# Decoder layer in split fp32 products: filler, value products and decoding reordered at the start and in head 0

### Which function is being tuned?

```python
x = x + attn(layernorm(x), Wq, Wk, Wv, Wo)              # 16 heads of 128, rotary embedding, causal
x = x + xattn(layernorm(x), ctx, Wq, bq, Wk, bk)        # softmax(query @ key.T) of ctx, 512 x 512
x = x + ffn(layernorm(x), gate, up, down)               # 4096 wide, tanh gelu, weights in 4-bit codes
# attn, for each head:
q, k = rope(x @ Wq), rope(x @ Wk)
scores = where(causal, NEG_INF, q @ k.T * scale)
ctx = softmax(scores) @ (x @ Wv)                        # then ctx @ Wo
```

### What was edited?

It halves the filler products ahead of the first query; moves the first of four chunks of value tile 1 ahead of the transposes of the others' tokens; moves the low part of value tile 0 of the first group on VectorE from before the rotary tables to after the query's and keys' low parts; in head 0 has VectorE mask the scores before it separates the codes; and in head 0 puts the contexts between the third and the fourth chunk of the value tile. The lists of ScalarE and GpSimd are not changed.

```diff
-FIRST_WAIT = 18
+FIRST_WAIT = 9
 # TensorE
-            def values(g, t):
+            def values(g, t, chunks=range(KC)):
...
-                for c in range(KC):
+                for c in chunks:
...
-                last.then_inc(s_v, 1)
+                if KC - 1 in chunks:
+                    last.then_inc(s_v, 1)
...
             first_query()
             first_keys(False)
             values(0, 0)
+            values(0, 1, range(1))
             transpose_x(2)
             transpose_x(3)
-            values(0, 1)
+            values(0, 1, range(1, KC))
             rows_of_roots()
             first_keys(True)
...
                 transpose_probs(s)
-                if s in VALUES:
+                if s == 0:
+                    values(*VALUES[s], range(KC - 1))
+                    contexts(s)
+                    values(*VALUES[s], range(KC - 1, KC))
+                elif s in VALUES:
                     values(*VALUES[s])
                     contexts(s)
-                    for t in range(QT if s > 0 else 0):
+                    for t in range(QT):
                         output_tile(s - 1, t, s)
 # VectorE
             lo_of_x(2)
             lo_of_x(3)
-            lo_of_values(0, 0)
             dve.wait_ge(s_rope, 16)
...
             lo_of_qk(0, 0)
             lo_of_qk(0, 1)
+            lo_of_values(0, 0)
             dve.wait_ge(s_mask, 16)
...
-                if s < DECODED_IN_HEADS:
+                if 0 < s < DECODED_IN_HEADS:
                     separate(s)
                 mask_and_maxima(s)
+                if s == 0:
+                    separate(s)
                 if s < DECODED_IN_HEADS:
                     combine(s)
```

### Where does the old version spend its time?

The page is one execution under the profiler, slowest core; times in us unless marked ns, Lnnn a source line. Parts: engine busy times, 40 slices in busy tenths (PEclk is TensorE's granted clock), DMA queues, the critical chain, the costliest instruction groups (busy, mean ns, idle before and its releaser), DMA issues.

```text
span 363.3 us, 6054 instructions; the slowest of 8 cores (363.3 to 364.0 us)
## 1 busy us (share of the span) xinstructions
PE 351.2 (97%) x2178; PEld 310.6 (86%) x2178; DVE 314.2 (86%) x640; ACT 197.2 (54%) x346; POOL 79.2 (22%) x53
## 2 busy tenths in 40 slices
PE   8999899999999999999999798899999999999996
PEld 8988788888888888887776578899999999999995
DVE  5989889788797877878678898999999999999953
ACT  3448655766557665566676623565444444555520
POOL 0055345533355412442554000000000000000000
PEclk9999999999999999999999999999999999999999
DMA  7995554437642264321110000001011100000001
GB/s 195 296 272 115 152 135 97 103 81 137 172 131 71 53 185 110 108 81 31 51 60 0 1 2 26 33 29 31 30 44 41 35 29 31 29 31 0 2 0 58
DMA packets 13852, 28.03 MB, mean 77 GB/s; under 512 B 1664, under 2 KB 4480, under 8 KB 13824
## 3 DMA queue, kind: packets, MB, share of 16 engines
q1 hardware_dynamic: 13824, 27.66, 28.1%
HBM read 27.13 MB, written 0.52 MB: 76 GB/s over the span
## 4 chain that ended last, share of the span: by engine, by line
PE 86%; DVE 9%; issue 2%; ACT 2%; POOL 0%; DVEq 0%; POOLq 0%; ACTq 0%
PE bank L408 24%; PE bank L410 23%; PE bank L409 23%; PE bank L570 2%; PE bank L488 2%; PE bank L531 2%; PE bank L512 2%; PE bank L515 2%; PE bank L513 2%; DVE w_f L1058 1%; DVE w_lo L1064 1%; PE bank L546 1%; DVE ln_stats L898 1%; PE bank L526 1%; PE bank L536 1%
## 5 line engine op out<-in xcount | busy, mean ns | idle before, releaser
L408 PE MATMUL bank<-xT,w_hi 128*128 128x256 f32 x252 | 70.9, 281 | 0.0
L410 PE MATMUL bank<-xT,w_lo 128*128 128x256 f32 x252 | 70.9, 281 | 0.0
L409 PE MATMUL bank<-xT,w_hi 128*128 128x256 f32 x252 | 70.8, 281 | 0.0
L710 ACT ACTIVATE w_hi<-w_f 128x1024 fp32r<-128x1024 f32 x48 | 50.5, 1056 | 28.6 <-DVE w_f L1058 27.7
L374 POOL TENSOR_TENSOR wh_lo<-wqk_raw,wh_hi 128x1024 fp32r<-128x1024 f32 x15 | 36.0, 2399 | 106.8 <-ACT wh_hi L710 106.8
L1064 DVE TENSOR_TENSOR w_lo<-w_f,w_hi 128x1024 fp32r<-128x1024 f32 x45 | 53.7, 1220 | 0.3 <-ACT w_hi L710 0.3
L409 PEld LDWEIGHTS bank<-xT,w_hi 128*128 128x128 f32 x252 | 47.6, 189 | 0.5
L408 PEld LDWEIGHTS bank<-xT,w_hi 128*128 128x128 f32 x252 | 47.5, 189 | 0.5
L410 PEld LDWEIGHTS bank<-xT,w_lo 128*128 128x128 f32 x252 | 47.5, 189 | 0.0
L408 PE MATMUL bank<-xT,wh_hi 128*128 128x256 f32 (+1 forms) x132 | 44.5, 337 | 0.0
L410 PE MATMUL bank<-xT,wh_lo 128*128 128x256 f32 (+1 forms) x132 | 44.0, 333 | 0.0
(11 more groups left out here) (129 smaller groups left out, 813.2 us busy)
## 6 DMA issues: line engine op xcount, KB each, us to landing
wqk_raw<-wqk_in SPq DMA_DIRECT2D x16, 512.0 KB, 3.7
wv_raw<-wv_in SPq DMA_DIRECT2D x16, 256.0 KB, 6.9
wo_raw<-wo_in SPq DMA_DIRECT2D x16, 256.0 KB, 4.4
scales_gu<-scales_gu_in SPq DMA_DIRECT2D x16, 256.0 KB, 3.2
packed<-codes_in SPq DMA_DIRECT2D x16, 192.0 KB, 5.4
x<-x_in SPq DMA_DIRECT2D x2, 256.0 KB, 3.2
x_others<-x_in SPq DMA_DIRECT2D x2, 256.0 KB, 8.4
rope_t<-rope_in SPq DMA_DIRECT2D x1, 512.0 KB, 9.0
```

The source lines that it names most:

```text
L408: pe.matmul(dst, hi, rhi, start=first, stop=False)
L409: pe.matmul(dst, hi, rlo, start=False, stop=False)
L410: return pe.matmul(dst, lo, rhi, start=False, stop=last)
L710: act.activation(dst, src, ACT.Copy).then_inc(done, 1)
```

### What were the times without the change?

| | before |
|---|---|
| median of 3 runs | 367.23 us (366.58 to 382.18) |
| the profiled execution: its own time, its span | 366.53 us, 363.3 us |
| TensorE busy | 351.2 us, 97% |
| VectorE busy | 314.2 us, 86% |
| ScalarE busy | 197.2 us, 54% |
| GpSimd busy | 79.2 us, 22% |
| granted clock of TensorE, every slice | full |

### What happened to the run time?

Run time stayed within half a per cent, up by 0.44%.

| | before | after |
|---|---|---|
| median of 11 runs | 367.29 us | 368.85 us |
| ratio, 95% interval | | 1.0044 [1.0031, 1.0057] |
| profiled execution: time, span of the slowest core | 366.53, 364.0 us | 368.28, 366.0 us |
| spans of the eight cores | 363.3 to 364.0 us | 364.0 to 366.0 us |
| mean granted clock of the eight cores | 0.999 to 1.000 | 0.994 to 0.995 on six, 0.999 and 1.000 on two |

The ratio is worth 1.6 us [1.1, 2.1]. It leaves out the runs in which a die was disturbed; the medians of all 11 runs happen to say the same.

The account below looks back on a forecast made before the run. TensorE, busy for 97% of the span, was taken to bound the kernel. A gain of 1.4 us up to head 0's scores would be spent by head 1's, with 0.2 us lost: 367.4 us, between 366.0 and 368.7 us.

Parts of the forecast that it names:

- the sum: Up to the scores of head 1: the early gain of 1.4 us is spent, with 0.2 us lost.
- the first query would start 1.5 us earlier: Kernel start: nine fewer fillers save 2.1 us, but the query waits for its weights' low part until about 9.9 us.
- this gain would not last through head 0: VectorE in head 0: no idle time, inverse sums 0 to 0.8 us earlier, probabilities' low part ends at about 37 us.
- 2.1 us with hand-overs: Before head 1's scores: tile copy 0.69 us, its low part 0.75, context's low part 0.43, all bare; 1.15 us was covered before.
- the scores of head 1 would start 0.3 us later: End of head 0: last value chunk at about 38.0 us, then 2.1 us bare, so start at about 40.1 us against 39.78.
- what less filler at the start would do: Strongest slower case: clock falls over some 8 us of products, taking twice as long, for 375 us; over 2% slower, chance 0.02.

### Why was the prediction wrong?

The kernel became slower by 0.44%, 368.85 us against 367.29. The main cause is the last chunk of the value tile behind the contexts of head 0. ScalarE and VectorE still took the tile's copy and low part ahead of the context's, so TensorE stood idle for 1.99 us ahead of the scores of head 1, on every core; on six of eight cores its granted clock then fell from 1.00 to 0.50 (1.2 GHz instead of 2.4) until about 44.5 us, which made head 1 take 12.85 us instead of 11.31. With the idle time filled with products that nobody needs, and nothing else changed, the clock held on all eight cores, head 1 took 11.31 us, and the kernel took 1.0009 of the time of the kernel before (in a later series, taken to be on a second chip; the changed kernel took 1.0044 on the first).

- The forecast was 367.4 us, no change that can be measured, between 366.0 and 368.7 us. The time came out 0.15 us above that range, and the kernel is slower beyond the interval of the ratio. That it came so near is no merit of the sum: it left out a fall of the clock that cost 1.55 us in head 1, several times the 0.2 us that it forecast in all.
- That the first query would start 1.5 us earlier, and all up to the scores of head 0 with it by 1.4 us: too much. The medians of the cores moved by 0.9 and 0.8 us. The prediction took the early times of a single core, the one on which the first query began latest (11.45 us; the median is 11.05), and cores of two executions differ by such tenths. After the change the query waits for its weights' low part on VectorE, 0.24 us on one core, as predicted.
- That this gain would not last through head 0, since VectorE has no idle time there: right. The low part of the probabilities, which the contexts wait for, moved by only 0.2 us, though TensorE reached the transposes 0.8 us earlier.
- That from the last value chunk to the scores of head 1 the copy of the tile (0.69 us), its low part (0.75) and the context's low part (0.43) would stand bare, 2.1 us with hand-overs: right. From the end of the chunk before the wait, the trace gives 38.53 to 40.52 us, and the same three operations fill it. With the context's copy and low part taken ahead of the tile's, the stall was 0.3 us and the kernel 0.36% faster than before the change.
- That the scores of head 1 would start 0.3 us later (40.1 us against 39.78): the start came 0.8 us later (40.24 against 39.46 in the medians). Of the 0.5 us between them, 0.3 is the chain of VectorE, which gained 0.2 us where about 0.5 us was taken. Most of the rest is the contexts and the last chunk: they ended 1.26 us behind the low part of the probabilities on one core (37.27 to 38.53 us), where 1.0 us was taken. The sum then entered the 0.3 us as 0.2.
- The step that failed outright: that the idle time costs only itself. The sum held the 2.1 us as a wait and left the clock at its higher level behind it, a term of nothing where the runs show 1.55 us in head 1. The clock was in the prediction, but as what less filler at the start would do, with a price of 8 us. With the short filler kept and the value tile whole again, the clock held on all eight cores and the kernel was 0.26% faster than before; with the full filler and only the order of contexts and last chunk changed, the clock fell on three of eight cores and the kernel was 1.06% slower (some 1.7 us of these 4.1 us are transfers of the output that took longer at the very end, for a reason that is not known). So the shorter filler is neither enough for the fall nor needed for it. The Trainium skill, "TensorE: Matmul & The Clock Gate", section "What's actually happening", says that the gate sets the clock by how busy the array has been recently, with half and full rate as its levels; by that rule, the 0.50 right behind the idle time and the 1.00 ahead of it and from 44.6 us on agree.

What stays open: why, after the same 1.99 us of idle time, two of eight cores of the changed kernel kept their clock in the profiled execution (five of eight in the kernel with that order alone). The time is that of the slowest core, so one core that falls is enough; in each execution of the changed kernel that the ratio uses at least three did. Also, nothing was run that parts the gain of the shorter filler from that of the early chunk, of the low part moved on VectorE and of the masks ahead of decoding; together, with the value tile whole, they bring 1.0 us.

### What carries over to other kernels?

When an operation of the busiest engine is moved behind another, read the lists of the engines that take its result: they still handle results in the old order, and a result that is ready early waits behind one that has become late. Move the consumers with it: here the change lost 0.44% without this and gained 0.36% with it, each against the kernel before on its own chip. And price a new idle time of TensorE by what its clock does afterwards too; if the wait can't be removed, a few products in it can be cheaper than the wait alone: with seven of them (1.72 us) the ratio was 1.0009 on one chip, without them 1.0044 on the other.

### What did the runs show of the hardware?

- The clock fell after an idle time of 1.99 us amid a stretch in which TensorE was otherwise busy, on six of eight cores in one kernel and three of eight in another. After 1.35 to 1.38 us, after 1.02 us and after 0.3 to 0.4 us of idle time at the same place, each in the profiled execution of another kernel, it fell on none of eight. Within head 1 the fall showed 0.7 us after TensorE had started again on one core (at 41.2 us), at once on another (at 40.3 us), and lasted some 3.4 us, at a cost of 1.55 us in head 1.
- In the profiled executions of the experiments the chip, taken to be another than the first, granted 1.00 up to 229 to 232 us and 0.81 from there to the end, on all cores, where the first chip granted 1.00 up to TensorE's last product (but for the fall in head 1 of the changed kernel). One and the same kernel took 382.82 us on the one and 367.29 on the other. The Trainium skill, "TensorE: Matmul & The Clock Gate", section "Seeing it yourself", tells of a limiter that takes a die to 13/16 of the clock within about 5 to 20 us once three of its cores run dense matmuls. The level agrees with the 0.81. The delay does not: all eight cores ran matmuls almost without a break from 8 us on, and the clock stood at 1.00 for some 220 us more. Ratios taken on the same chip were still tight enough to tell 0.3% apart.
- The time from TensorE's last product to the end of the span, in which the output is written, was 3.1 to 3.4 us on every core of five kernels; in a sixth, with the same code there, it was 4.2 to 5.3 us on six of eight cores, up to 2.2 us more.
